# Attention loop of a two-layer block: two heads at once on 64-row tiles, in periods of half a head pair

**Profile.** The page is one execution under the profiler, slowest core; times in us unless marked ns, Lnnn a source line. Parts: engine busy times, 40 slices in busy tenths (PEclk is TensorE's granted clock), DMA queues, the critical chain, the costliest instruction groups (busy, mean ns, idle before and its releaser), DMA issues. The chain is left out here.

```text
span 438.9 us, 7443 instructions
## 1 busy us (share of the span) xinstructions
PE 385.8 (88%) x2334; PEld 281.2 (64%) x2334; DVE 297.2 (68%) x683; ACT 272.5 (62%) x635; POOL 192.8 (44%) x165
## 2 busy tenths in 40 slices
PE   1899895457999999999999999999999977659996
PEld 1568564345767667677677677677676656448794
DVE  2375557547787787888888878878877537982333
ACT  2145842228777777877877877777778577416441
POOL 5200653646475565564664564664663022063000
PEclk9999996659999999999999999999999995859999
DMA  8400000390000000000000000000000000000001
GB/s 226 135 1 0 3 0 0 99 330 3 2 0 3 0 1 0 3 0 1 2 0 0 0 0 0 0 1 1 0 3 0 1 2 1 1 0 1 1 1 48
DMA packets 7500, 9.58 MB, mean 22 GB/s; under 512 B 371, under 2 KB 4270, under 8 KB 7470
## 3 DMA queue, kind: packets, MB, share of 16 engines
q1 hardware_dynamic: 5646, 7.11, 5.3%
q10 hardware_dynamic: 1824, 2.10, 1.6%
HBM read 8.68 MB, written 0.52 MB: 21 GB/s over the span
## 5 line engine op out<-in xcount | busy, mean ns | idle before, releaser
L894 DVE TENSOR_REDUCE negmax<-pair 128x1 f32<-128x512 f32 x128 | 87.9, 687 | 27.7 <-PE pair L1305 27.2
L602 ACT ACTIVATE probs<-pair,negmax 128x512 f32<-128x512 f32 x128 | 88.1, 688 | 26.4 <-PE bank L1113 17.0
L431 POOL TENSOR_TENSOR qk_rstd<-qk_ms,minus_half 128x8 f32<-128x8 f32 x32 | 52.9, 1653 | 66.2 <-DVE qk_ms L865 66.0
L1113 PE MATMUL bank<-ident,probs 128*128 128x128 f32 x512 | 76.7, 272 | 0.3 <-ACT probs L602 0.3
L608 ACT ACTIVATE probs_T<-bank 128x512 f32<-128x512 f32 x96 | 57.1, 595 | 27.6 <-PE bank L1113 27.6
L1113 PEld LDWEIGHTS bank<-ident,probs 128*128 128x128 f32 x512 | 62.6, 140 | 13.5 <-ACT probs L602 0.5
L1304 PE MATMUL pair<-k_s,q_s 128*128 128x512 f32 x128 | 61.5, 480 | 3.3 <-ACT probs L602 1.9
L1328 PE MATMUL bank<-probs_T,v_s 128*64 128x512 f32 x240 | 58.1, 605 | 0.0
L1305 PE MATMUL pair<-lows,q_s 128*128 128x512 f32 x128 | 50.6, 395 | 0.0
L1304 PEld LDWEIGHTS pair<-k_s,q_s 128*128 128x128 f32 x128 | 24.3, 190 | 35.3 <-issue 17.0
L439 POOL TENSOR_TENSOR lows<-kq,k_s 64x512 fp32r<-64x512 f32 x32 | 41.5, 1296 | 10.4 <-DVE k_s L880 5.8
(11 more groups left out here) (273 smaller groups left out, 738.4 us busy)
## 6 DMA issues: line engine op xcount, KB each, us to landing
fc_raw<-in_L_cond_fc2s_dram SPq DMA_DIRECT2D x1, 2048.0 KB, 15.2
x_in<-in_x_dram ACTq DMA_DIRECT2D x1, 512.0 KB, 4.3
w<-in_L_cond_mlp_w_dram SPq DMA_DIRECT2D x2, 256.0 KB, 3.7
wout<-in_L_cond_Wout_dram SPq DMA_DIRECT2D x1, 512.0 KB
b_all<-in_L_cond_b2s_dram SPq DMA_DIRECT2D x1, 512.0 KB, 11.7
out_dram<-final SPq DMA_DIRECT2D x2, 256.0 KB, 2.4
film<-in_L_cond_film_w_dram SPq DMA_DIRECT2D x2, 128.0 KB, 5.6
wq<-in_L_cond_q_w_dram SPq DMA_DIRECT2D x1, 64.0 KB, 7.7
```

Of the source, the lines that this page charges most:

```text
L431: pool.tensor_tensor(qk_rstd[:, :, :].rearrange("p c t -> p (c t)"), qk_ms[:, :, :].rearrange("p c t -> p (c t)"), minus_half[:, 0:8], ALU ...
L602: act.activation(probs[:, c % 2, :], bank[c % 2][:, :], ACT.Exp, bias=negmax[:, c:c + 1], accum_out=row_sum[:, j // 2 % 2, j % 2, c:c + 1] ...
L894: dve.tensor_reduce(negmax[:, s:s + 1], bank[s % 2][:, :], AX, ALU.max, negate=True)\
L1113: last = pe.transpose(dst[:, n * P:n * P + P], s, ident[:, :])
```

**Timings so far.**

| | us |
|---|---|
| median of three runs | 438.54 (437.68 to 440.07) |
| the profiled execution, its own time | 440.68 |
| its span in the trace | 438.9 |
| TensorE busy in the span | 385.8 (88%) |
| VectorE busy | 297.2 (68%) |
| ScalarE busy | 272.5 (62%) |
| GpSimd busy | 192.8 (44%) |

**Task.**

```python
B, N, D = 2, 512, 128;  H, HD = 16, 64;  E, DD = 8, 512
h = _ln(x, ln1_g, ln1_b) + shift
qkv = (h @ Wqkv.T).reshape(b, n, 3, H, HD)
q = _ln(qkv[:, :, 0].transpose(0, 2, 1, 3), qn_g, qn_b)
k = _ln(qkv[:, :, 1].transpose(0, 2, 1, 3), kn_g, kn_b)
v = qkv[:, :, 2].transpose(0, 2, 1, 3)
scores = jnp.einsum('bhnd,bhmd->bhnm', q, k) / jnp.sqrt(jnp.float32(HD))
o = jnp.einsum('bhnm,bhmd->bhnd', jax.nn.softmax(scores, axis=-1), v)
x = x + o.transpose(0, 2, 1, 3).reshape(b, n, H * HD) @ Wout.T
gate = jax.nn.softmax(tok @ Wgate.T, axis=-1)      # tok: the 1024 tokens
vals, idx = jax.lax.top_k(gate.T, 128)             # each expert takes 128 tokens
# chosen tokens: _ln, fc1, gelu, fc2, times their gate, added back to tok
```

**Patch.** The split of scores goes. Keys and queries of two heads stand in the two halves of the partitions (`keys_T`, `queries_T`), and a block of 128 queries is two 32-bit matmuls over 64 rows each, into two banks. The transposes of a block's probabilities become sixteen, of 64 rows each; the upper and the lower rows go to two banks (4 and 6), of which ScalarE copies one and VectorE the other. The loop is written out in 32 periods (`r`), each of two blocks of two heads; a batch is finished before the next begins. Raw projections are copied to SBUF, and GpSimd does squares and normalisation there. Token normalisation of batch 0 moves into the loop's second half. Outside the loop the turned weights are made from half transposes, VectorE makes all one-hot matrices, and the expert transposes are spread otherwise. The diff, cut to its core:

```diff
 # TensorE
+            def project(p):
+                b, g, half = place(p)
+                wait(pe, v_placed, {1: 0, 2: 1, 3: 2}.get(p, p))
+                pe.wait_ge(w_split, weights_ready(g))
+                pe.wait_ge(h_split, b + 1)
 ...
-                pe.matmul(bank[c % 2][:, :], q_s[:, slot, h, at], k_s[:, slot, h, :], start=True, stop=False)
-                pe.matmul(bank[c % 2][:, :], q_s[:, slot, h, at], lows[:, slot, h, :],
-                          start=False, stop=True).then_inc(scores_done, 1)
+            def scores(t):
+                i, c = t // 4, t % 4
+                wait(pe, exp_done, 2 * t - 2)
+                if c == 0:
+                    pe.wait_ge(kq_affine, 2 * i + 2)
+                for h in range(2):
+                    rows = slice(h * HD, h * HD + HD)
+                    pe.matmul(bank[2 * (t % 2) + h][:, :], queries_T[rows, i % 2, c * P:c * P + P],
+                              keys_T[rows, i % 2, :], start=True, stop=True).then_inc(scores_done, 1)
+            def turn_probs(t):
+                r = t // 2
+                pe.wait_ge(exp_done, 2 * t + 2)
+                wait(pe, copied_act, t)
+                wait(pe, copied_dve, t)
+                if t % 2 == 0:
+                    pe.wait_ge(kq_affine, min(r + 3, HALVES))
+                    pe.wait_ge(v_placed, min(r + 5, HALVES))
+                    wait(pe, recT_copied, r)
+                for n in range(2 * NC):
+                    for q in range(2):
+                        rows = slice(q * HD, q * HD + HD)
+                        last = pe.transpose(bank[(4, 6)[q]][:, n * HD:n * HD + HD],
+                                            probs[rows, t % 2, n // NC, n % NC * P:n % NC * P + P],
+                                            ident[rows, rows])
+                        if n == 2 * NC - 1:
+                            last.then_inc(probsT_done, 1)
+            def turn_recip(r):
+                pe.wait_ge(rec_spread, r + 1)
+                pe.wait_ge(copied_dve, 2 * r + 2)
 ...
+            def mix(r):
 ...
+                for k in range(NC):
+                    for h in range(2):
+                        last = pe.matmul(bank[5][h * HD:h * HD + HD, 0:2 * P], v_s[:, m % 4, k, h * HD:h * HD + HD],
+                                         probs_T[:, r % 2, h, k, :], start=(k == 0), stop=(k == NC - 1))
+            for r in range(HALVES):
+                turn_probs(2 * r)
+                if 2 * r + 2 < STEPS:
+                    scores(2 * r + 2)
+                turn_probs(2 * r + 1)
+                if 2 * r + 3 < STEPS:
+                    scores(2 * r + 3)
+                if r:
+                    project_out(r - 1)
+                if r + 3 < HALVES:
+                    turn_piece(r + 3)
+                turn_recip(r)
+                if r + 5 < HALVES:
+                    project(r + 5)
+                if r == HALVES - 1:
+                    pe.wait_ge(copied_act, STEPS)
+                    turn_tokens(0)
+                mix(r)
 # ScalarE
+            for r in range(HALVES):
+                copy_probs(2 * r)
+                copy_probs(2 * r + 1)
+                if 2 * r + 2 < STEPS:
+                    exponential(2 * r + 2, 0)
+                    exponential(2 * r + 2, 1)
+                if r + 3 < HALVES:
+                    piece_affine(r + 3)
+                if 2 * r + 3 < STEPS:
+                    exponential(2 * r + 3, 0)
+                if r + 5 < HALVES:
+                    piece_raw(r + 5)
+                copy_recip(r)
+                if 2 * r + 3 < STEPS:
+                    exponential(2 * r + 3, 1)
+                early = r - EARLY_TOKENS
 ...
 # VectorE
+            for r in range(HALVES):
+                if r:
+                    half_scale(r - 1)
+                half_recip(r)
+                copy_probs(2 * r)
+                if 2 * r + 2 < STEPS:
+                    maximum(2 * r + 2, 0)
+                copy_probs(2 * r + 1)
+                if 2 * r + 2 < STEPS:
+                    maximum(2 * r + 2, 1)
+                    maximum(2 * r + 3, 0)
+                if r:
+                    half_add(r - 1)
+                if 2 * r + 3 < STEPS:
+                    maximum(2 * r + 3, 1)
+                if r + 4 < HALVES:
+                    piece_ss(r + 4)
 # GpSimd
+            for r in range(HALVES):
+                spread_recip(r)
+                if r + 3 < HALVES:
+                    piece_norm(r + 3)
+                if r + 4 < HALVES:
+                    piece_square(r + 4)
+                    piece_scale(r + 4)
 ...
 # after the loop: VectorE, TensorE
-            for c in range(TC // 4 * 3):
-                for e in range(E):
-                    last = dve.tensor_scalar(onehot[:, c, e, :], iota_row[:, :], slot_of[:, c, e:e + 1], None,
-                                             ALU.is_equal)
-                last.then_inc(hot_dve, 1)
+            for c in range(TC):
+                dve.tensor_tensor(onehot[:, c, :, :], iota_row[:, :].unsqueeze(1).to_broadcast([P, E, CAP]),
+                                  spread(slot_of[:, c, :], [P, E, CAP]), ALU.is_equal).then_inc(hot_dve, 1)
 ...
-                for k in range(2 * n + 2, min(2 * n + 4, 2 * E)):
-                    turn_experts(k)
+                if n < 2 * E - LATE_TURNS - 2:
+                    turn_experts(n + 2)
```

More of the change, by code:

```diff
@@ L169, in film_attention_then_expert_choice @@
         w_lo = loop("w_lo", [P, HP, W2], F32R)
-        loop2_start = loop.at
+        qk_raw = loop("qk_raw", [P, 2, 2, 4, HD])
         qk_sq = loop("qk_sq", [P, 2, 4, HD])
@@ L176, in film_attention_then_expert_choice @@
         v_s = loop("v_s", [P, 4, NC, 2 * HD])
[L177 to L192, removed]
+        keys_T = loop("keys_T", [P, 2, N])
+        queries_T = loop("queries_T", [P, 2, N])
+        negmax = loop("negmax", [P, 2, 2])
+        probs = loop("probs", [P, 2, 2, N])
+        row_sum = loop("row_sum", [P, 2, 2, 2])
+        o_rec = loop("o_rec", [P, 2, 2])
+        rec_wide = loop("rec_wide", [P, 2, 2, HD])
+        rec_T = loop("rec_T", [P, 2, P])
+        o_T = loop("o_T", [P, 2, P])
+        probs_T = loop("probs_T", [P, 2, 2, NC, 2 * P])
+        moe = Area(w_start)
         onehot = moe("onehot", [P, TC, E, CAP], F32R)
         onehot_T = moe("onehot_T", [P, E, TOK], F32R)
[L195 to L199, removed]
         y_hi = Area(area_start)("y_hi", [P, E, D], F32R)
@@ L226, in film_attention_then_expert_choice @@
         w_slot = moe("w_slot", [P, E])
+        tokens = Area(max(loop.at, moe.at))
+        tn = tokens("tn", [P, TC, D])
+        tn_hi = tokens("tn_hi", [P, TC, D], F32R)
+        tn_lo = tokens("tn_lo", [P, TC, D], F32R)
+        xa_T = tokens("xa_T", [P, TOK])
+        tn_sq = tokens("tn_sq", [P, TC, D])
         early_in, late_in, film1_in, film2_in, wada_in, x_loaded, qkv_in, bcast_in, mlp_in, wqkv_in, wout_in, fc_in = (
@@ L282, in in_banks, with place, weights_ready, weight_banks @@
         def in_banks(p):
[L284 to L300, removed]
+            return pair0 if p in (1, 3) else pair
+        def place(r):
+            return r // (2 * HP), r // 2 % HP, r % 2
+        def weights_ready(g):
+            return 1 if g < HP // 2 else g - HP // 2 + 2
         def attended(b):
-            return PAIRS - (B - 1 - b) + b
-        COPY_DVE = 2
-        POOL_HEADS = HP * 3 // 4
+            return 2 * HP * (b + 1)
         QK_BANKS, WOUT_BANKS, V_BANKS = 2 * KC // 4, KC // 4, KC // 4
         W_BANKS = QK_BANKS + WOUT_BANKS + V_BANKS
+        def weight_banks(m):
+            return (5, 3, 5, 5)[m]
+        EARLY_TOKENS = 2 * HP + 2
+        def turned(p):
+            return bank[5] if p == 1 else bank[4]
         def col(name, i=0):
@@ L324, in film_attention_then_expert_choice @@
             ("b1s", b1s.rearrange("e (a d) -> (e a) d", d=P)))]
-        for name, halves in (("kq_g", (kn_g, qn_g)), ("kq_b", (kn_b, qn_b))):
+        for name, v in (("keys_g", kn_g), ("keys_b", kn_b), ("queries_g", qn_g), ("queries_b", qn_b)):
             r = late_at(name)
-            for half, v in enumerate(halves):
+            for half in range(2):
                 late_loads.append((late_rows[r:r + 1, half * HD:half * HD + HD], v.rearrange("(a d) -> a d", a=1)))
@@ L444, in spread_recip @@
-            def spread_recip(i):
-                wait(pool, o_rec_done, i + 1)
-                wait(pool, recT_done, i)
-                pool.tensor_tensor(rec_wide[:, :, :, :],
[L448 to L473, removed]
+            def piece_norm(p):
+                pool.wait_ge(rstd_done, p + 1)
+                wait(pool, kqT_done, p - 1)
+                pool.tensor_tensor(qk_n[:, p % 2, :, :, :], qk_raw[:, p % 2, :, :, :],
+                                   spread(qk_rstd[:, :, :], [P, 2, 4, HD]), ALU.mult).then_inc(normed, 1)
@@ L474, in _, with spread_recip, token_scale @@
+            def spread_recip(r):
+                pool.wait_ge(o_rec_done, r + 1)
```

(284 more changed lines are left out.)

327 lines of the change are left out of this document (82 added, 245 removed).

**Effect.** Run time went down by 6.7%.

The changed kernel takes 409.12 us (median of four runs, 407.33 to 410.97) against 438.51 us: a ratio of 0.9326, 95% interval 0.9275 to 0.9378, 29.4 us less. The profiled execution took 410.97 us, its span is 409.2 us.

A forecast was written before the change was run, and what follows sets the result against it. TensorE bound the old loop and its sum was to stay near 8 us; ScalarE's list and idle time were to make the period 8.5. 438.5 + 15 (loop) - 6 (ends) = 447 us, range 422 to 482.

The forecast's parts named there:

- The bound: In the loop before the change, TensorE was taken as the bound: 79.97 of 80 us busy, 8.0 us per unit.
- the price of a half transpose: In turning a block's probabilities, sixteen half transposes, two abreast, were taken as 0.88 us if the weight loads set them.
- The second step: In the new loop, ScalarE's 6.9 us of instructions plus waits of 1.4 and 0.2 us were to make the period 8.5 us.
- The idle time between the copies: Between ScalarE's two copies, TensorE's scores (0.93 us) and turn (0.88) against one 0.6 us copy were to leave 1.4 us idle.
- Scores: In the loop, two heads' products side by side were to cost 0.93 us, scores falling from about 2.2 to 1.9 us per half.
- The ends: Outside the loop, 10 us off for prologue and tail, 4 us back for token work in ScalarE's loop; estimates without a row.
- The other side that was named: In the loop, half transposes at 0.44 us, idle 0.9 and period 7.9 were to give 430 us; chance of faster 0.35.

**Why the prediction was wrong.**

The forecast was 447 us, slower than before; the kernel takes 409.12 us, 29.4 us less than before.

**The main cause.** TensorE's own time for four blocks of one head each (a period of the new loop) fell from 8.0 to 7.41 us, and what brought it down is that the probabilities are turned in half transposes (64 rows each) on the two row halves abreast: the sixteen of a block, both heads together, take 0.53 to 0.55 us. With full 128x128 transposes put back alone the kernel took 436.52 us, 27.4 us more and only 0.5% under the kernel before, and its period 8.39 us. With the same half transposes as eight of the upper rows and then eight of the lower, instead of alternately, it took 424.93 us. Between the traces before and after, the loop gave 22.4 us, the stretch in front of it 5.0 and the one behind it 2.3.

**The bound: right.** The prediction began with TensorE as the bound of the loop, and it still is: 73.71 of 74.10 us busy in ten periods, and a kernel with ScalarE's exponentials cut to half their columns kept the period of 7.41 us and took 405.62 us.

**The step that failed: the price of a half transpose.** The prediction took sixteen half transposes of a block as 0.88 us, "two abreast", "if the weight loads set them", as much as the full ones that they replace, and so let TensorE's sum "stay near 8 us". They take 0.55. A half transpose moves half the columns of a full one and, alone, follows the other after 0.06 us instead of 0.11; with a neighbour on the other 64 rows two go in that time. No floor of the loads shows at the supposed height: where the half transposes stand in two groups of eight, a load of 64 rows by 128 columns starts after another on the same rows in 0.32/5 = 0.064 us, though each is recorded as 0.14 us long. The Trainium skill, page "TensorE: Matmul & The Clock Gate", section "LDWEIGHTS (loading the stationary operand)", gives a load as columns/1.2 ns whatever its rows, by estimate 107 ns for 128 columns; as the least distance between loads this trace has 64 ns, and the measurement decides. The same page's section "Part 3: Packing small matmuls — row/col tiling" says that products on different row groups start some 4 ns apart; the changed kernel's trace agrees in the first turn of a period, with starts at 206.68 and 206.69 us, and has 0.03 us in the second, at 208.28 and 208.31.

**The second step: ScalarE's list as the new bound.** The prediction added up 6.9 us of ScalarE instructions per period, 1.4 us of idle time between its two copies and 0.2 behind them, and came to 8.5 us. The idle time between the copies is there, 1.0 us, but the list is 6.0 us: lengths were summed of instructions that overlap. ScalarE in the changed kernel, then in the kernel before:

```profile
207.32 0.60 ACT L598 ACTIVATE probs_T<-bank 128x512 f32<-128x512 f32 x1 [0.33 <-PE pair L1285]
208.91 0.60 ACT L598 ACTIVATE probs_T<-bank 128x512 f32<-128x512 f32 x1 [0.99 <-PE pair L1285]
209.41 0.68 ACT L589 ACTIVATE probs<-pair,negmax 128x512 f32<-128x512 f32 x1
```

```profile
224.85 0.69 ACT L602 ACTIVATE probs<-pair,negmax 128x512 f32<-128x512 f32 x1 [0.90 <-PE bank L1113]
225.43 0.19 ACT L602 ACTIVATION_READ_ACCUMULATOR probs<-pair,negmax 128x1 f32 x1
225.53 0.77 ACT L594 ACTIVATE kq<-bank,cols 128x512 f32<-128x512 f32 x1
```

A copy of 0.60 us starts at 208.91 and the exponential behind it at 209.41; an exponential starts at 224.85 and what follows it and its sum's reading at 225.53, 0.68 us later and not 0.89. With 6.0 in place of 6.9 the prediction's own sum is 7.6 us, under the 8 that it gave TensorE. Even with the full transposes restored, whose turn of 1.02 us is slower than the 0.88 supposed, TensorE was busy 80.00 of 80 us and the period was its 8.39. Had the order held as forecast, cutting the exponentials would have shortened the period; it did not.

**Scores: right in kind.** They were to fall a little, from 2.2 to 1.9 us per period, by two products side by side in 0.93 us. They take 1.03 and 1.07 to the next group's start, 2.1 per period. With both heads' products on the same 64 rows they take 1.86, and the kernel 459.78 us, 50.7 more. Their gain over the split form is small: with full transposes back, the loop from the first to the last exponential is 258.7 us, against 252.8 before the change. Without the half transposes, the 64-row scores and the rest of the new order thus lose 6 us in the loop. Half transposes in the kernel before, with its split scores, were not tried, so whether the new scores are needed for the gain stays open.

**The ends: about right.** 10 us were taken off for a shorter prologue and tail, and 4 put back for batch 0's token work in the loop. The traces have 5.0 us in front of the loop and 2.3 behind it; the 5.0 is uncertain by some 3 us, since the first exponential starts at 91.8 us in this trace and as early as 88.2 in one with the same instructions in front of it. Which of the changes outside the loop gave them was not tried apart. The token work cost TensorE 0.8 us in the loop, and not 4: in four periods TensorE waits 0.2 us for ScalarE's copy, which stands right behind the token work's squares there, and these periods take 7.61 us instead of 7.41. With the shorter exponentials the four waits are gone. The value product's waits for the addition into x come later, from 301 us on, in periods without a projection.

```profile
PE bank L1318 <- DVE x_att L904: 1.0, 3, 0.6
PE bank L1285 <- ACT probs_T L598: 0.8, 4, 0.2
```

**The other side that was named: too small.** The prediction's way to a faster kernel was just this, half transposes at half the time, 0.44 us, and gave it 430 us. It kept the over-long ScalarE list and so a period of 7.9 us (its own terms, 6.9, 0.9 and 0.2, add up to 8.0); the loop's measured period, with turns of 0.53 to 0.55 us, is TensorE's 7.41.

**What to carry to other kernels.**

Take what a group of instructions costs from the distance between starts, on every engine that pipelines: sums of lengths put ScalarE's list 0.9 us too high here and made a bound of an engine that was not one. Where work can be cut into two halves of 64 rows, price the two as abreast, but only when neighbours in the stream alternate between the row halves; the same sixteen transposes in two runs of eight lost 15.8 us. When a change rewrites a whole loop, look for the one operation that the bound engine does most often (here the turn of 128 blocks of one head) and price that first.

**What the runs showed of the hardware.**

- Half transposes (64 rows, 64 columns moved) on alternating row halves: a pair every 0.06 us; on one row half alone: one every 0.06 us. Full 128x128 ones: one every 0.11 us.
- TensorE does not keep the program's order between row groups: with the eight transposes of the upper rows in front of the eight of the lower, the first score product, on the upper rows, started at 203.92 us by the trace, and the last three transposes of the lower rows, which stand before it in the program, from 203.98 us on.
- Two 32-bit products of 64 rows and 512 columns take 1.03 us on two row groups and 1.86 on one.
- A full turn of one head, to the next group's start, cost 0.42 us in the kernel before (mean of eight in one pair's time, 0.35 to 0.57) and 0.51 in the new order (0.49 and 0.53); why is open.
